# Second attention's front: the order of features, router logits, keys and memory among the first slots

## What was changed

VectorE's loop over the chunks makes the products, the second half of the normalised rows' remainder, and the remainders of chunks 0 and 2 only. GpSimd makes the other six remainders and all eight features: ScalarE leaves relu(row) and exp(-relu(-row)) in memory and GpSimd adds the two. Each chunk has its own place, so no chunk waits for an earlier one's feature. Key chunks come first in the order of the features. The router's logits are computed turned: the router's weights, padded with zeros to 128 columns, are loaded on TensorE and the tokens stream past in 12 matmuls of 512 columns (before: 48 matmuls with the tokens loaded and 8 columns of router streaming), then ScalarE copies them out and TensorE turns them in eight transposes. They stand in slots 0, 2 and 4; both batches' keys are turned in slots 6 and 8, and both memory products stand in slots 10 and 12, in the banks of the scores. The values have a bank for each pair of tiles. The loads of the first expert chunk no longer wait for the memory products.

The diff, cut:

```diff
@@ -914,7 +914,7 @@
 
         STEPS = BATCH * KC
         L1a = layout(farena, FWORDS, rope=(4, SEQ), w_raw=(3, KC, D), cos=(SEQ,), sin=(SEQ,), blocks=(HM, DH1 + 1),
-                     gate=(HEADS1,), w_out=(KC, D), rot=(2, KC, SEQ), low=(KC, SEQ), k_feat=(KC, SEQ),
+                     gate=(HEADS1,), w_out=(KC, D), k_feat=(STEPS, SEQ), low=(STEPS, SEQ),
...
         CHUNKS = 2 * BATCH * KC
         rope_pair = [L1a["rope"][:, 0:2, :], L1a["rope"][:, 2:4, :],
                      L1a["w_raw"].rearrange("p w c d -> p (w c d)")[:, 0:2 * SEQ].rearrange("p (k t) -> p k t", k=2)]
-        rot = L1a["rot"].rearrange("p a c t -> p (a c) t")
+        query_low = L1a["attended"].rearrange("p s k h c -> p (s k h c)")[:, 0:STEPS * SEQ].rearrange(
+            "p (s t) -> p s t", s=STEPS)
+        FEATS = [c for w in (1, 0) for c in range(CHUNKS) if c // 2 % 2 == w]
+        logits_turned = farena[0:E1, 2560:2560 + TOKENS]
+
+        def rotated(c):
+            b, w, m = c // 4, c // 2 % 2, c % 2
+            return L1a["k_feat" if w else "q_feat"][:, KC * b + m, :]
+
+        def lowered(c):
+            b, w, m = c // 4, c // 2 % 2, c % 2
+            return (L1a["low"] if w else query_low)[:, KC * b + m, :]
 
         def l1_pool_project(pool):
             pool.wait_ge(s_l1_raw, 16 * N_L1)
...
-            nc.gpsimd.tensor_tensor(M1["router_hi"].rearrange(flat), router1.rearrange(flat), one(KC * E1),
+            flat = "p w c e -> p (w c e)"
+            router = rarena[:, ROUTER_AT:ROUTER_AT + 2 * KC * P].rearrange("p (w c e) -> p w c e", w=2, c=KC)
+            nc.gpsimd.memset(f(router.rearrange(flat)), 0.0).then_inc(s_m1_router, 1)
+            pool.wait_ge(s_m1_router, 1)
+            nc.gpsimd.tensor_tensor(router[:, 0, :, 0:E1], router1, one(KC * E1).rearrange("p (c e) -> p c e", c=KC),
                                     ALU.mult).then_inc(s_m1_router, 1)
-            pool.wait_ge(s_m1_router, 1)
-            nc.gpsimd.tensor_tensor(M1["router_lo"].rearrange(flat), router1.rearrange(flat),
-                                    f(M1["router_hi"].rearrange(flat)), ALU.subtract).then_inc(s_m1_router, 1)
+            pool.wait_ge(s_m1_router, 2)
+            nc.gpsimd.tensor_tensor(router[:, 1, :, 0:E1], router1, f(router[:, 0, :, 0:E1]),
+                                    ALU.subtract).then_inc(s_m1_router, 1)
...
-            for c in range(CHUNKS + 1):
-                if c < CHUNKS:
-                    pool.wait_ge(s_rope, 2 * (c + 1))
-                    if c >= 4:
-                        pool.wait_ge(s_feat, c - 3)
-                    t = rope_pair[c % 3]
-                    nc.gpsimd.tensor_tensor(rot[:, c % 4, :], t[:, 0, :], t[:, 1, :],
-                                            ALU.add if c % 2 else ALU.subtract).then_inc(s_rot, 1)
-                if c % 2:
-                    rotated_lo(pool, nc.gpsimd, c - 1, s_lo1_even)
+            def rotate(c):
+                pool.wait_ge(s_rope, 2 * (c + 1))
+                t = rope_pair[c % 3]
+                nc.gpsimd.tensor_tensor(rotated(c), t[:, 0, :], t[:, 1, :],
+                                        ALU.add if c % 2 else ALU.subtract).then_inc(s_rot, 1)
+
+            def feature(i):
+                c = FEATS[i]
+                pool.wait_ge(s_neg1, 2 * i + 2)
+                pool.wait_ge(s_exp1, i + 1)
+                nc.gpsimd.tensor_tensor(rotated(c), rotated(c), lowered(c), ALU.add).then_inc(s_feat, 1)
+
+            def low_part(c):
+                if c == 6:
+                    pool.wait_ge(s_lo1_even, 2)
+                rotated_lo(pool, nc.gpsimd, c, s_lo1_odd if c % 2 else s_lo1_even)
+
+            rotate(0)
+            rotate(1)
+            rotate(2)
+            low_part(1)
+            rotate(3)
+            rotate(4)
+            low_part(3)
+            rotate(5)
+            rotate(6)
+            feature(0)
+            rotate(7)
+            low_part(6)
+            low_part(7)
+            feature(1)
+            low_part(4)
+            low_part(5)
+            feature(2)
+            feature(3)
+            for i in range(4, CHUNKS):
+                feature(i)
 
...
-        keys_bank = (bank[0:2], (bank[5], bank[7]))
+        keys_bank = (bank[5:7], bank[3:5])
 
         def l1_turn_keys(pe, b):
-            pe.wait_ge(s_feat, 4 * b + 4)
-            if b:
-                pe.wait_ge(s_k_rows, 2)
+            pe.wait_ge(s_feat, 2 * b + 2)
+            if b == 0:
+                pe.wait_ge(s_lgT, 2)
             for tt in range(QT):
                 for m in range(KC):
                     mm = nc.tensor.transpose(keys_bank[b][tt // 2][:, ((tt % 2) * KC + m) * P:((tt % 2) * KC + m + 1) * P],
-                                             L1a["k_feat"][:, m, tt * P:(tt + 1) * P], ident[:, :])
+                                             L1a["k_feat"][:, KC * b + m, tt * P:(tt + 1) * P], ident[:, :])
                 if tt % 2:
                     mm.then_inc(s_kT, 1)
 
...
             pe.wait_ge(s_k_rows, 2 * b + 2)
-            if b:
-                pe.wait_ge(s_values, NT)
+            turn_free(pe, "keyed", b)
             for m in range(KC):
                 st = KC * b + m
                 for kt in range(QT):
-                    mm = nc.tensor.matmul(bank[4 + st][:, 0:HM * C], L1a["k_rows"][:, QT * b + kt, m * P:(m + 1) * P],
+                    mm = nc.tensor.matmul(turn_bank("keyed", b)[:, m * HM * C:(m + 1) * HM * C], L1a["k_rows"][:, QT * b + kt, m * P:(m + 1) * P],
                                           L1a["values"][:, st, kt, :, :].rearrange("p h c -> p (h c)"),
                                           start=(kt == 0), stop=(kt == QT - 1))
...
@@ -1048,13 +1088,11 @@
 
             def project_values(j):
 
-                pe.wait_ge(s_xnl, min(8, 7 + j))
+                pe.wait_ge(s_xnl, max(6, 5 + j))
                 if j == 0:
                     pe.wait_ge(s_l1_w, 3)
-                if j >= 2:
-                    pe.wait_ge(s_values, 2 * (j - 1))
                 for t in (2 * j, 2 * j + 1):
-                    mm = three(bank[2 + j % 2][:, (t % 2) * D:(t % 2 + 1) * D],
+                    mm = three(bank[j][:, (t % 2) * D:(t % 2 + 1) * D],
                                [lambda c, v=v: v[:, c, t * P:(t + 1) * P] for v in (xnT_hi, xnT_lo)],
                                [lambda c, v=v: v[:, 2, c, :] for v in (R1["w_hi"], R1["w_lo"])])
                 mm.then_inc(s_v1, 1)
@@ -1067,11 +1105,7 @@
             project_values(1)
             project(3)
             project_values(2)
-            l1_turn_keys(pe, 0)
             project_values(3)
-            pe.wait_ge(s_ones, 2)
-            pe.wait_ge(s_rope, 2 * CHUNKS - 4)
-            l1_memory(pe, 0)
 
         def l1_copy_keys(act, b):
             for r in range(2):
@@ -1086,61 +1120,68 @@
                 for t in (2 * j, 2 * j + 1):
                     b, kt = t // QT, t % QT
                     nc.scalar.activation(L1a["values"][:, KC * b:KC * (b + 1), kt, :, 0:DH1],
-                                         bank[2 + j % 2][:, (t % 2) * D:(t % 2 + 1) * D]
+                                         bank[j][:, (t % 2) * D:(t % 2 + 1) * D]
                                          .rearrange("p (m h d) -> p m h d", m=KC, h=HM), ACT.Identity).then_inc(s_values, 1)
 
-            for c in range(CHUNKS):
+            def high_part(c):
                 b, w, m = c // 4, c // 2 % 2, c % 2
                 act.wait_ge(s_rot, c + 1)
-                if c >= 2:
-                    act.wait_ge(s_feat, c - 1)
-                nc.scalar.activation(L1a["low"][:, m, :], rot[:, c % 4, :], ACT.Relu, scale=-1.0).then_inc(s_neg1, 1)
-                nc.scalar.activation(R1["qk"][:, 2 * w, KC * b + m, :], rot[:, c % 4, :], ACT.Identity).then_inc(s_hi1, 1)
-                act.wait_ge(s_neg1, c + 1)
-                nc.scalar.activation(L1a["low"][:, m, :], L1a["low"][:, m, :], ACT.Exp, scale=-1.0).then_inc(s_exp1, 1)
-                if c == 2:
-                    act.wait_ge(s_ones, 2)
-                if c in (2, 4, 6, 7):
-                    copy_values((c - 1) // 2)
-                if c == 5:
-                    l1_copy_keys(act, 0)
+                nc.scalar.activation(R1["qk"][:, 2 * w, KC * b + m, :], rotated(c), ACT.Identity).then_inc(s_hi1, 1)
+
+            act.wait_ge(s_ones, 2)
+            high_part(0)
+            high_part(1)
+            copy_values(0)
+            high_part(2)
+            copy_values(1)
+            high_part(3)
+            l1_lower(act, 0)
+            high_part(4)
+            l1_lower(act, 1)
+            high_part(5)
+            copy_values(2)
+            high_part(6)
+            copy_values(3)
+            high_part(7)
+            l1_lower(act, 2)
+            l1_lower(act, 3)
+
+        LOW_PARTS = {0: (s_lo1_even, 1), 2: (s_lo1_even, 2), 6: (s_lo1_even, 3), 4: (s_lo1_even, 4),
+                     1: (s_lo1_odd, 1), 3: (s_lo1_odd, 2), 7: (s_lo1_odd, 3), 5: (s_lo1_odd, 4)}
+
```

(164 more changed lines are left out.)

1 line of the change is left out of this document (removed).

## The computation

```python
x = layernorm(x)                                    # (2, 512, 256)
q, k, v = x @ Wq.T, x @ Wk.T, x @ Wv.T
q = q * cos + rotate_half(q) * sin                  # k likewise
q, k, v = split_heads(q), split_heads(k), split_heads(v)     # 16 heads of 16
k_feat, q_feat = elu(k) + 1.0, elu(q) + 1.0
memory = einsum('bhsd,bhse->bhde', k_feat, v)
mem_out = einsum('bhsd,bhde->bhse', q_feat, memory) / einsum('bhsd,bhd->bhs', q_feat, k_feat.sum(2))[..., None]
attn = softmax(q @ k.T * scale) @ v
out = (g * mem_out + (1 - g) * attn) @ Wo.T
router_logits = x @ gate_w.T                        # 8 experts, top 2, softmax
```

## Where the time went without the edit

| what | value |
|---|---|
| time, median of 3 runs | 744.09 us (741.78 to 747.93) |
| profiled execution, its own time | 748.2 us |
| span of that profile | 746.4 us |
| TensorE matmul busy | 696.2 us, 93% |
| VectorE busy | 470.9 us, 63% |
| ScalarE busy | 371.6 us, 50% |
| GpSimd busy | 325.3 us, 44% |
| mean granted TensorE clock | 0.954 |
| chain that ended last, TensorE | 48% |
| chain that ended last, GpSimd | 18% |

### One profiled run, no edit

The page is one execution under the profiler, slowest core; times in us unless marked ns, Lnnn a source line. Parts: engine busy times, 40 slices in busy tenths (PEclk is TensorE's granted clock), DMA queues, the critical chain, the costliest instruction groups (busy, mean ns, idle before and its releaser), DMA issues.

```text
span 746.4 us, 12609 instructions
## 1 busy us (share of the span) xinstructions
PE 696.2 (93%) x3790; PEld 537.1 (72%) x3790; DVE 470.9 (63%) x1153; ACT 371.6 (50%) x768; POOL 325.3 (44%) x399
## 2 busy tenths in 40 slices
PE   3889999999999999999999997978999999999996
PEld 2668888988888888888876665756533345877775
DVE  6577577576757757675466786695687985333333
ACT  2466466464646656464254662560376786222221
POOL 4666483367524673254041455450200000477774
PEclk9999999999999999999799999885589999999999
DMA  6100010011101200000044650054043201233331
GB/s 222 44 14 29 29 58 1 1 43 30 44 0 42 66 1 0 1 0 1 0 142 143 203 185 0 1 90 81 22 68 63 44 2 57 65 99 98 99 100 62
DMA packets 24100, 41.99 MB, mean 56 GB/s; under 512 B 5976, under 2 KB 12888, under 8 KB 24048
## 3 DMA queue, kind: packets, MB, share of 16 engines
q1 hardware_dynamic: 24048, 41.41, 20.0%
HBM read 33.89 MB, written 1.15 MB: 47 GB/s over the span
## 4 chain that ended last, share of the span: by engine, by line
PE 48%; POOL 18%; issue 17%; DVE 10%; ACT 4%; DMA 1%; POOLq 1%; SPq 1%; DVEq 0%; ACTq 0%
PE bank L332 5%; PE bank L1306 4%; PE bank L1286 4%; POOL farena L499 4%; PE bank L684 4%; PE bank L1659 3%; POOL rarena L1605 3%; PE bank L1703 2%; DVE farena L1404 2%; DVE bank L406 2%; PE bank L676 2%; PE bank L677 2%; PE bank L1274 2%; POOL rarena L1621 2%; ACT rarena L384 2%
## 5 line engine op out<-in xcount | busy, mean ns | idle before, releaser
L499 POOL TENSOR_TENSOR farena<-farena,small 128x128 f32<-128x128 f32 (+3 forms) x128 | 91.4, 720 | 173.4 <-DVE small L427 171.0
L361 ACT ACTIVATE farena<-bank,small 128x128 f32<-128x128 f32 (+3 forms) x128 | 67.6, 528 | 109.5 <-DVE small L406 108.8
L1404 DVE TENSOR_REDUCE farena<-bank 128x1 f32<-128x512 f32 x128 | 80.1, 684 | 20.8 <-PE bank L1286 20.7
L332 PE MATMUL bank<-xnT_hi,rarena 128*128 128x512 f32 x256 | 83.0, 407 | 1.5 <-DVE xnT_lo L125 1.4
L1375 ACT ACTIVATE farena<-bank 128x1024 f32<-128x1024 f32 x64 | 63.2, 1022 | 34.6 <-PE bank L1274 34.1
L354 ACT ACTIVATE rarena<-bank 128x512 fp32r<-128x512 f32 (+3 forms) x128 | 55.6, 435 | 39.7 <-PE bank L294 39.3
L413 DVE TENSOR_TENSOR rarena<-bank,rarena 128x512 fp32r<-128x512 f32 (+3 forms) x128 | 62.2, 486 | 4.9 <-ACT rarena L354 4.2
L406 DVE CUSTOM_DVE_ANT_0 bank<-bank,mask 128x128 f32<-128x128 f32 (+3 forms) x128 | 62.9, 491 | 2.7 <-PE bank L310 1.9
L438 DVE SCALAR_TENSOR_TENSOR rarena<-bank,small,rarena 128x512 fp32r<-128x512 f32 x64 | 47.6, 744 | 20.8 <-ACT rarena L384 20.8
L1286 PE MATMUL bank<-rarena 48*128 48x512 f32 x128 | 53.9, 534 | 6.5 <-DVE farena L1404 3.2
L1806 DVE TENSOR_TENSOR farena<-bank,farena 128x512 f32<-128x512 f32 x22 | 15.2, 691 | 66.2 <-PE bank L1659 66.2
(11 more groups left out here) (205 smaller groups left out, 1839.2 us busy)
## 6 DMA issues: line engine op xcount, KB each, us to landing
rarena<-routed SPq DMA_DIRECT2D x20, 512.0 KB, 3.9
rarena<-rarena SPq DMA_DIRECT2D x96, 64.0 KB, 2.3
farena<-in_m_chunk SPq DMA_DIRECT2D x33, 128.0 KB, 2.2
farena<-in_w_qk SPq DMA_DIRECT2D x16, 256.0 KB, 2.6
farena<-in_m_expert SPq DMA_DIRECT2D x16, 192.0 KB, 2.7
farena<-in_w_v SPq DMA_DIRECT2D x4, 512.0 KB, 3.3
farena<-in_w_o SPq DMA_DIRECT2D x4, 512.0 KB, 3.3
X<-in_x SPq DMA_DIRECT2D x2, 512.0 KB, 4.5
```

What stands on the lines that cost most here:

```text
L332: mm = nc.tensor.matmul(out, lhs, rhs, start=(m == 0), stop=(m == len(terms) - 1))
L361: nc.scalar.activation(prob[:, uu % 4, tri(i):tri(i) + w], score_bank[i % 2][:, 0:w], ACT.Exp, bias=neg_max[:, i:i + 1], scale=-1.0, accum ...
L499: nc.gpsimd.tensor_tensor(p, p, row_inv[:, uu % 2, i:i + 1].broadcast_to((P, (i + 1) * P)), ALU.mult).then_inc(s_prob, 1)
L1404: nc.vector.tensor_reduce(L1b["row_max"][:, q % 2, i, 2 * (n // QT % 2) + j:2 * (n // QT % 2) + j + 1], turn_bank("score", 2 * n + j), X_AXIS,
```

## Timing with the edit

Change in run time: -0.43%.

The change made the kernel 0.4% faster: 741.42 us (median of 20 runs, 737.67 to 744.84) against 743.52 us (20 runs, 741.78 to 748.14). The ratio of the times is 0.9957, with a 95% interval of 0.9940 to 0.9974, so some 3.2 us (1.9 to 4.5) where 8 were forecast; the two medians by themselves lie 2.1 us apart.

The account below looks back on a forecast made before the run. The prediction took the kernel between normalisation and first turned tile to be bound by VectorE, then by an order of waits. The tile, at about 519 instead of 527.15, saves 8 us: 744.1 less 8 gives 736 us, range 730 to 744.

Parts of the forecast that it names:

- the earlier start of the attention slots: Between normalisation and first scores: VectorE, left with only products and three remainders, lets the first row maximum come 8 us earlier.
- the first row maximum at 490.5: At the start of attention: predicted at about 490.5 instead of 498.43, with GpSimd paying the features behind the rotations.
- The logits' step: In the slots holding the router's logits: they were to cost TensorE about 5 us in place of 10.
- a first turned tile near 510: Behind the first scores: where the tile could come on the scores alone, against 527.15 before; the sync queue would prevent it.
- the sync queue set the first turned tile: Ahead of that tile: pair transfers end near 513.5, then the maxima, so the tile comes at about 519, 8 us earlier.
- the 3 us for landing: Between the maxima's issue and the first turned tile: estimated landing time, added to 2.48 us of issue to give 5.5.
- behind it the stage runs as before, so the gain reaches the end: From the first turned tile to the kernel's end: nothing changes, so the full 8 us come off 744.1, giving 736.
- The slower side: In attention: TensorE idles for maxima and late key features, half clock lasts 20 us longer, time near 752; over 1% slower: 0.10.
- Its 7 and 8 us: In the slower case: 7 us for the longer half clock and some 8 more for GpSimd's lateness.

## Review

### Why the prediction was wrong

The direction was right, the size was not: 8 us were forecast and about 3.2 measured.

**The main cause.** The forecast took the earlier start of the attention slots (VectorE freed of the features) for the gain. That start came, 6 us earlier, and is worth nothing that these runs can show, because the work moved to make room for it landed inside the slots. With everything of the change but the new logits the kernel took 1.0018 of the time before (0.9994 to 1.0042), no gain; the shifted bank rotation, told below, is in that time with 1.5 to 1.9 us (0.0020 to 0.0026), so the early start and the moved work together come to a gain of 0.2 to 0.6 us, less than the interval. With the new logits alone, features, keys and memory left as they were, it took 0.9919 (0.9890 to 0.9949), about 6.0 us faster (0.0081 of 743.8; the medians lie 4.8 us apart). The whole change took 0.9957 (0.9940 to 0.9974), and 0.9911 (0.9885 to 0.9936), timed on another occasion, with the rotation put back, which is what the logits alone give. So the gain is the logits'; the early start and the work moved into the slots cancel, within these intervals.

**Step by step.** The forecast put the first row maximum at 490.5; it came at 491.39, and 6.0 to 6.4 us earlier than in the two traces of before when counted from the same point of the program, the first residual sum ahead of the second normalisation. That step held, but VectorE is no longer what it waits for: TensorE stood still for 3.00 us before the first scores until ScalarE had copied the values. The logits' step held too: 5 us of TensorE in place of 10 were forecast; the products took 4.5 (2.86 and 1.60) in place of 9.1, plus 0.66 for turning them, and alone they brought the first value product 3.5 us forward (70.9 us after that sum, 74.4 before).

The forecast that the scores alone would allow a first turned tile near 510 named no price for the first batch's keys and memory product in the slots. In the kernel before TensorE made these ahead of the slots, in 1.54 and 2.03 us, after waiting 2.54 us for VectorE's features; now they are in line with the scores, 1.97 and 4.00 us of TensorE in the trace after, at a granted clock of 0.50 and 0.51. With the old logits in the changed kernel the stretch from the first row maximum to the first value product grew from 34.0 and 34.4 to 41.0 us, and TensorE's busy time in it by 6.0 to 6.2, as much as these two take (6.0); that eats the whole early start. No run put the two back ahead of the slots, so this rests on the traces. With the new logits the stretch was 34.4 and 37.3 us in two kernels with the same code there.

The forecast then let the sync queue set the first turned tile, at about 519: the pairs' transfers from 481.5 to 513.5, and 5.5 us from the maxima's issue to the tile. The tile came at 517.16, and the queue was indeed only just in time: the issue of its last pair transfer ended at 512.78, the maxima were issued at 512.83, and the tile followed 4.3 us later. So this step held. Of the forecast's 5.5 us, the 3 us for landing were an estimate for which it named no row; the maxima's transfers took 1.8 us from issue to landing in the median (1.6 to 3.6).

But the first turned tile was the wrong mark. Behind it stood the second memory product, its masks, the gates and the copy of the logits, which were done by then in the kernel before. From first turned tile to first value product took 5.3 us before and 8.6 after, so that a tile 9.4 us earlier became a product 6.0 us earlier. Moving TensorE's wait for the copied logits two slots back left the product where it was (68.5 against 68.4 us): from the second memory product on it took 6.34 us in place of 7.41, but that memory product stood 1.25 us later in this trace, and TensorE still waited 1.01 us for a row maximum that VectorE takes up only behind the same masks, gates and copy.

**The step that failed** is "behind it the stage runs as before, so the gain reaches the end": the 8 us forecast at the first turned tile were carried to the end unchanged. Behind the tile, 3.4 of its 9.4 us went before the first value product, as just said, and more went at the end of attention. There, two turns more among the three score banks shifted the rotation, and at the join with the experts the first two projections waited for a later mixing and for the last turned z (the attention's output). The stretch from the last value product to the first store took 113.1 to 113.2 us in all four kernels built with the shifted rotation, 111.6 before, and 111.3 with one spare turn that shifts it back. That is 1.5 to 1.9 us lost by a change in bookkeeping.

Between the two the traces do not settle the account. Counted from the same point, the fourth value product came at 80.1 us after the change, and at 87.6 and 83.9 in two traces of the kernel before, which differ by the half clock. One pair of traces thus shows 7.5 us, the other 3.8. The means of these two and of two kernels with the changed code in that stretch (80.1 and 82.8) differ by 4.3 us, and less the rotation's 1.5 to 1.9 us that is 2.4 to 2.8, near the 3.2 measured. With so few traces that nearness can be luck, for the stretch from the fourth to the last value product varies as much: 82.2 and 80.8 us before, 83.6 after, 80.5 to 83.3 in the others. Part of that is TensorE waiting for a transfer of the maxima, 0.93 to 1.28 us in three of the eight traces, with the shifted rotation and without. In the trace after, the issue of one such transfer had taken 1.96 us (0.59 in the median):

```profile
608.92 0.50 PE L1317 MATMUL bank<-rarena 49*128 49x512 f32 x2 [1.28 <-DMA rarena<-farena]
```

**The slower side**, TensorE idling at the half clock and a time near 752 us, did not come: between the first row maximum and the first value product the granted clock was 0.71 after the change and 0.58 before. Its 7 and 8 us come to 751 when they are added to the forecast of 736; from the 744.1 of the kernel before they would have given 759, and the forecast did not say which it meant.

### What to carry to other kernels

Work that an engine does while it would wait for another anyway adds nothing to the time; before that wait is taken away, price the work in the place where it will stand, at the clock of that place (here 3.6 us of TensorE ahead of the slots, 6.0 among them). A start that comes earlier is a gain only if a mark behind all the moved work, here the first value product, comes earlier too. Where buffers rotate by position in a list, adding two entries changes which buffer every later user gets, and so what it waits for (here 1.5 to 1.9 us): look at the last user of each buffer at the next join.

### What the runs showed of the hardware

Sixty-four times the columns cost little more than twice the time. With the tokens loaded and 8 columns of router streaming, twelve matmuls took 1.43 us at the full clock and 2.65 at the half (0.12 and 0.22 us each); with the router held and 512 columns of tokens streaming, six took 1.60 us at the full and 2.86 at the half clock (0.27 and 0.48 each), and a quarter as many are needed.

VectorE's feature (two inputs in SBUF, 128x512) took 0.68 us at best and 1.48 in the median, 1.78 at most, in the kernel before, where GpSimd's sums ran beside it; GpSimd's rotations took 1.65 us in the median there and 1.30 after the features had left VectorE. The Trainium skill, GPSIMD Engine Reference, section 1 (Specifications), says that GpSimd shares its SBUF interfaces with VectorE and contends with VectorE's instructions of two SBUF inputs; the traces agree for these features, by these numbers, and in that VectorE's sixteen products beside them, with one input from PSUM, took 0.67 to 0.69 us throughout. Not each instruction of two SBUF inputs was slowed: VectorE's four remainders took 0.68 us each.

The same instructions after the same first 74.38 us ran three steps in 13.17 us at a granted clock of 0.52 and in 9.53 at 0.91. Two traces of one kernel can differ by 3.6 us for this alone, more than the gain. The Trainium skill, TensorE: Matmul & The Clock Gate, Part 1, says that the clock has two levels and that activity releases the lower one; the traces agree with the two levels (1.2 and 2.4 GHz: a granted 0.50 from 530 to 540 us and 1.00 from 580 to 600 us of the trace before), but 2.77 us of filler right ahead of the slots did not keep the lower one out of them.
